# Two more tables by one-hot lookup, and every tile moved by ScalarE and VectorE, in a recommendation tower on one core

## The chip, the core and the metric

One core of a Trainium2 chip runs the whole program. The metric is the device time of one execution in microseconds; the kernel before took 125.8 us, the median of three runs (125.27 to 127.47). Engines are TensorE (PE), VectorE (DVE), ScalarE (ACT), GpSimd (POOL) and SyncE (SP), each with its own queue, which it works through in order; semaphores join the queues.

## The reference

For each of 512 samples 26 rows are looked up in 26 embedding tables, one by each of its ids (`e`, 26 x 128). With the sample's dense vector as field 0 that makes 27 fields of 128 numbers. The products of all pairs of different fields, the dense vector, and the dense vector once more go through two layers with bias and ReLU and one without:

```python
combined = concatenate([dense_output[:, None, :], e], axis=1)          # 512 x 27 x 128
interactions = einsum('bfd,bgd->bfg', combined, combined)              # 27 x 27 products
z = concatenate([dense_output, interactions[:, iu, ju]], axis=1)       # iu < ju: 351 pairs
h = concatenate([z, dense_output], axis=1)                             # 512 x 607
h = maximum(h @ W_top1 + b_top1, 0)                                    # 607 x 512
h = maximum(h @ W_top2 + b_top2, 0)                                    # 512 x 256
y = h @ W_top3                                                         # 512 x 1
```

All is float32. Fields 1, 13, 18, 20, 23, 24 and 26 have tables of 1000 rows; fields 12 and 21 have tables of 1250 rows. The largest table has 125000 rows.

## The kernel before, in words

**Fields come in two ways.** Seven fields (`ONEHOT`) are looked up by matmul for all 512 samples at once. SyncE loads the whole table (`load_table`, a ring of four places), TensorE spreads the ids over partitions (`spread_ids`), VectorE and ScalarE compare them with the row numbers (L658, and L503 with L508 for the last `KA` = 2 blocks of 125 rows), ScalarE rounds the table to `high` (L548), VectorE subtracts it to get `low` (L666), and TensorE sums the one-hot products of both (`look_up`, L346). A table of 1000 rows has 8 blocks, so 16 matmuls; one of 1250 rows would have 10. ScalarE then writes the found column into `CT` (`rows_found`), the array that holds all fields transposed.

The other 19 fields are gathered by GpSimd with one indirect DMA for each field and tile of 128 samples (L270), 76 in all, tile by tile, group by group (`GROUPS`, six groups). The rows have two buffers: a gather of tile 2 or 3 waits for the transposes of that group two tiles earlier. TensorE transposes a group into one of two PSUM tiles `pT` (L324), and VectorE or ScalarE (`BY_ACT`) copies it to `CT` (`evacuate_group`). Tile 0's groups are interleaved with the tables by `FIRST_GROUPS`.

**Each tile then runs these steps.** `products` multiplies every sample's fields by each other in two sets of 64 samples, 128 instructions each (L366). ScalarE copies a set's blocks 13 to 26 to `MG` (`base_columns`), VectorE merges the others in by a mask (`merge`, L616). A move brings `MG` to `Z`, whose partitions match the weights. `layer1_dense` (L371) and `layer1_pairs` (L381) add up in PSUM; `hidden1`, `layer2` (L394), `hidden2`, `layer3` (L402) and `result` (L640) follow. The engines share work in pairs: VectorE takes the first half of layer 1 and half of layer 2, ScalarE the second.

**The moves.** Tiles 0 and 1 (`BY_DMA` = 2) are moved by 16 DMAs each on SyncE's queue (L243), once both sets are merged. In tiles 2 and 3 ScalarE and VectorE each make 8 copies for each set (`move_merged`; ScalarE at L485, VectorE at L607 or L603). The last set of copies of a quadrant covers two blocks, the others four.

**Order is written out by hand**, in one list of calls for each engine. `layer1(t)` waits on `y_ready`, since layer 3's row lies in the PSUM bank of layer 1's blocks (`pY`). For the last tile layer 1 has places of its own (`last_blocks`). There layer 2 and 3 of tile 2 stand behind the products of tile 3, and the second half of tile 3's move stands behind `hidden2(2)`.

Of the kernel before, what the change touches and what calls it, by code (L numbers as in the profile page):

```python
# [19 lines left out]
ONEHOT = [1, 13, 18, 20, 23, 24, 26]  # L20
NOH = len(ONEHOT)
PT = 125
ROWS = {1: 1000, 13: 1000, 18: 1000, 20: 1000, 23: 1000, 24: 1000, 26: 1000}
# [9 lines left out]
GROUPS = [[2, 3, 4], [5, 6, 7, 8], [9, 10, 11, 12], [14, 15, 16, 17], [19, 21], [22, 25]]  # L33
# [43 lines left out]
def dlrm_tower(nc, dense, ids, ids_by_table, tables, w1, b1, w2, b2, w3, out):  # L77
# [3 lines left out]
    with ctx:  # L81
# [25 lines left out]
        w1s = sb("w1s", [P, HID1])  # L107
# [29 lines left out]
        last_blocks = [pS[:, 0, 0:P], pT[0][:, 0, :], pS[:, 1, 0:P], pT[1][:, 0, :]]  # L137
# [44 lines left out]
        z_in = [sem(f"z_in{t}") for t in range(BY_DMA)]  # L182
# [17 lines left out]
        def _(sp):  # L200
# [107 lines left out]
        def _(pe):  # L308
# [77 lines left out]
            def layer2(t):  # L386
# [3 lines left out]
                for k0, ready in ((0, h1_dve), (2, h1_act)):  # L390
                    pe.wait_ge(ready, t + 1)
                    for m in range(M2):
                        for k in (k0, k0 + 1):
                            last = nc.tensor.matmul(pH[m][:, 2, :], w2_sb[:, k, m * P:(m + 1) * P], h1[t % 2][:, k, :],  # L394
# [352 lines left out]
```

## Time and profile before

| What | Value |
|---|---|
| median of three runs | 125.8 us (125.27 to 127.47) |
| the profiled execution's own time | 124.36 us |
| its span | 122.6 us |
| TensorE busy / weight load busy | 96.2 us (78%) / 78.1 us (64%) |
| VectorE / ScalarE / GpSimd busy | 62.3 / 57.5 / 74.3 us |
| mean granted clock of TensorE | 0.916 |

The busy times are sums over stages of different kinds, and a wait names only what came last. The trace is read along the time axis: the tables to 42 us, then tiles 1 to 3 one behind another. The clock is given as a share of 2.4 GHz; 0.50 is 1.2 GHz.

### The profile page before, as it was taken

To read this page: it belongs to the slowest core of one execution; us is meant where nothing else is said; L and a number is where in the kernel's file an instruction comes from. 1 tells how busy PE (TensorE), PEld (TensorE's weight loads), DVE (VectorE), ACT (ScalarE), POOL (GpSimd) and SP (SyncE) were. 2 spreads that over 40 slices of the span, in tenths; PEclk is the share of its full clock that TensorE was granted. 3 is DMA by queue.
4 is the path that set the end of the run, shared out by engine and by line. 5 is a ranking of instruction groups with operands and counts; after the bars stand their busy time and mean duration, and the time that the engine had idled before them with its cause. 6 is when DMAs were issued, how large, how long until landed. Compare 5 with 4: busy or idle time off the path is not lost.

```text
span 122.6 us, 3516 instructions
## 1 busy us (share of the span) xinstructions
PE 96.2 (78%) x1480; PEld 78.1 (64%) x1480; DVE 62.3 (51%) x121; ACT 57.5 (47%) x104; POOL 74.3 (61%) x87
## 2 busy tenths in 40 slices
PE   4959999999999876439669877996343985699793
PEld 4637677686688565318659737875333984596790
DVE  5889999999999801610171050112168133155211
ACT  4497999799899221620110510232179024166121
POOL 4678787777877877878787777778787840000000
PEclk9999999999999999955579999999997699559999
DMA  3999999785494221323222331212121210000000
GB/s 56 232 237 223 215 201 178 197 224 140 121 319 96 64 71 48 79 65 85 70 70 67 78 78 46 64 43 68 44 70 43 70 43 0 5 5 0 0 0 1
DMA packets 8571, 11.39 MB, mean 93 GB/s; under 512 B 4096, under 2 KB 5888, under 8 KB 8544
## 3 DMA queue, kind: packets, MB, share of 16 engines
q1 hardware_dynamic: 6124, 6.19, 21.6%
q0 software_dynamic: 2432, 4.99, 15.6%
q8 instruction: 11, 0.18, 0.6%
q14 instruction: 4, 0.03, 0.1%
HBM read 10.70 MB, written 0.00 MB: 87 GB/s over the span
## 4 chain that ended last, share of the span: by engine, by line
PE 31%; POOL 30%; issue 16%; SPq 8%; ACT 6%; DMA 5%; DVE 3%; POOLq 0%
POOL rows L270 30%; PE pS L366 10%; PE pS L381 9%; SPq L243 8%; PE pS L394 6%; ACT Z L485 3%; PE pT L324 2%; DMA rows<-in_tbl_dram,ids_sb 2%; DMA ids_sb<-in_ids_dram 2%; ACT CT L485 2%; PE pT L381 1%; DMA Z<-MG 1%; PE pS L371 1%; DVE Z L603 1%; PE pS L402 1%
## 5 line engine op out<-in xcount | busy, mean ns | idle before, releaser
L270 POOL DMA_INDIRECT rows<-in_tbl_dram,ids_sb x76 | 73.0, 961 | 24.3 <-issue 22.2
L658 DVE TENSOR_TENSOR onehot<-row_f,pS 125x1536 fp32r<-125x1536 f32 x14 | 23.9, 1746 | 0.6 <-PE pS L333 0.6
L366 PE MATMUL pS<-CT 128*32 128x27 f32 x1024 | 15.4, 212 | 9.2 <-issue 5.2
L381 PE MATMUL pS<-Z,w1z 128*128 128x128 f32 x112 | 16.5, 294 | 7.1 <-ACT Z L485 3.7
L366 PEld LDWEIGHTS pS<-CT 128*32 128x32 f32 x1024 | 13.5, 128 | 12.0 <-issue 9.9
L381 PEld LDWEIGHTS pS<-Z,w1z 128*128 128x128 f32 x112 | 14.9, 207 | 7.9 <-DVE Z L607 3.8
L346 PE MATMUL pS<-onehot,high 125*128 125x512 f32 x56 | 16.0, 432 | 0.4 <-ACT high L485 0.4
L616 DVE COPY_PREDICATED MG<-mask,pS 128x208 f32<-128x208 int32 x8 | 3.0, 381 | 25.9 <-ACT MG L485 23.1
L324 PE MATMUL pT<-ident,rows 128*128 128x128 f32 x76 | 12.5, 291 | 3.9 <-DVE CT L603 2.5
L346 PE MATMUL pS<-onehot,low 125*128 125x512 f32 x56 | 14.0, 393 | 0.0
L485 ACT COPY CT<-pT 128x512 f32<-128x512 f32 (+1 forms) x12 | 11.1, 926 | 5.8 <-PE pT L324 5.8
L346 PEld LDWEIGHTS pS<-onehot,high 125*128 125x128 f32 x56 | 11.0, 208 | 3.3 <-ACT high L485 0.8
L324 PEld LDWEIGHTS pT<-ident,rows 128*128 128x128 f32 x76 | 8.5, 145 | 7.2 <-issue 4.2
L529 ACT ACTIVATE h<-pS,b_sb 128x128 f32<-128x128 f32 x7 | 2.2, 364 | 23.0 <-PE pS L381 18.8
L485 ACT COPY MG<-pS 128x224 f32<-128x224 f32 x8 | 2.8, 345 | 21.0 <-PE pS L366 21.0
L603 DVE COPY CT<-pT 128x384 f32<-128x384 f32 (+2 forms) x12 | 10.0, 833 | 4.7 <-PE pT L324 4.6
L346 PEld LDWEIGHTS pS<-onehot,low 125*128 125x128 f32 x56 | 10.4, 188 | 2.4 <-DVE low L666 0.2
L666 DVE TENSOR_TENSOR low<-tab,high 125x256 fp32r<-125x256 f32 x28 | 10.0, 417 | 0.4 <-ACT high L485 0.4
L394 PE MATMUL pS<-h,w_sb 128*128 128x128 f32 x64 | 9.4, 307 | 0.8 <-ACT h L529 0.8
L394 PEld LDWEIGHTS pS<-h,w_sb 128*128 128x128 f32 x64 | 8.7, 218 | 1.3 <-issue 0.8
L503 ACT ACTIVATE away<-pS,row_f 125x512 f32<-125x512 f32 x14 | 8.8, 682 | 1.5 <-PE pS L336 1.5
L485 ACT COPY CT<-pS 128x512 f32<-128x512 f32 x7 | 7.5, 1073 | 3.4 <-PE pS L346 2.8
(47 smaller groups left out, 83.6 us busy)
## 6 DMA issues: line engine op xcount, KB each, us to landing
tab<-in_tbl_dram SPq DMA_DIRECT2D x7, 480.0 KB
rows<-in_tbl_dram,ids_sb POOLq DMA_INDIRECT x76, 2.8
w1x<-in_W_top_dram SPq DMA_DIRECT2D x2, 256.0 KB, 6.2
w_sb<-in_W_top_dram SPq DMA_DIRECT2D x1, 512.0 KB, 10.6
Z<-MG SPq DMA_DIRECT2D x24, 16.0 KB
w1z<-in_W_top_dram SPq DMA_DIRECT2D x14, 26.0 KB
dense_sb<-in_r_dense_output_dram SPq DMA_DIRECT2D x1, 256.0 KB, 4.6
w1z<-in_W_top_dram SPq DMA_DIRECT2D x16, 4.0 KB
```

Of the source, the lines that this page charges most:

```text
L243: sp.dma_start(Z[t % 2][PAD * j:PAD * (j + 1), s, 0:n, :], MG[t % 2][PAD * s:PAD * (s + 1), KZ * j:KZ * j + n, :]).then_inc(z_in[t], 16)
L270: pool.indirect_dma_start(out=rows[t % 2][:, PLACE[f], :], out_offset=None, in_=tables[f - 1][:, :], in_offset=bass.IndirectOffsetOnAxis(a ...
L324: last = nc.tensor.transpose(pT[i % 2][:, n, :], rows[t % 2][:, PLACE[f], :], ident[:, :])
L346: last = nc.tensor.matmul(pF[i % 2], part[:, i % 2, k * DIM:(k + 1) * DIM], onehot[:, i % 2, k, :], start=(part is high and k == 0), stop= ...
L366: last = nc.tensor.matmul(gram_bank(t, r)[PAD * s:PAD * (s + 1), :, q], sample, sample[:, 0:FIELDS], start=True, stop=True)
L381: last = nc.tensor.matmul(layer1_block(t, m), w1z[:, k, m * P:(m + 1) * P], Z[t % 2][:, :, k, :], start=False, stop=(k == KZ - 1))
L394: last = nc.tensor.matmul(pH[m][:, 2, :], w2_sb[:, k, m * P:(m + 1) * P], h1[t % 2][:, k, :], start=(k == 0), stop=(k == M1 - 1))
L485: return nc.scalar.copy(dst, src)
L503: last = nc.scalar.activation(away[:, a, :], pJ[i % 2][0:PT, :], ACT.Abs, bias=rows_of(i)[:, k:k + 1], scale=-1.0)
L603: return nc.vector.tensor_copy(dst, src)
L658: nc.vector.tensor_tensor(onehot[:, i % 2, ks, :], rows_of(i)[:, ks, None].to_broadcast(shape), pI[i % 2][0:PT, None, :].to_broadcast(shap ...
L666: last = nc.vector.tensor_tensor(low[:, i % 2, cols], tab[:, i % TABS, cols], high[:, i % 2, cols].bitcast(fp32), ALU.subtract)
```

## The change

Fields 12 and 21 join the fields looked up by matmul, third and sixth in the order, and leave the gathers: nine tables (two of ten blocks), 17 gathered fields, 68 gathers, five groups. The DMA moves of tiles 0 and 1 are gone: ScalarE and VectorE move tiles 0, 1 and 2 as whole tiles (8 copies on each engine, twice as wide), and only tile 3 by sets. `layer1_pairs` waits for both engines' moves in every tile. `w1s` lies in the place of `w1x`'s first part. Transposes are placed differently between the layers. Layer 2 and 3 of tile 2 stand ahead of the products of tile 3, the dense part of layer 1 of tile 3 too, and each half of tile 3 is copied, merged and moved before the next. Layer 1's last blocks, layer 2 and layer 3 of tile 3 have other places in PSUM.

```diff
-ONEHOT = [1, 13, 18, 20, 23, 24, 26]
+ONEHOT = [1, 13, 12, 18, 20, 21, 23, 24, 26]
-GROUPS = [[2, 3, 4], [5, 6, 7, 8], [9, 10, 11, 12], [14, 15, 16, 17], [19, 21], [22, 25]]
+GROUPS = [[2, 3], [4, 5, 6, 7], [8, 9, 10, 11], [14, 15, 16, 17], [19, 22, 25]]
-FIRST_GROUPS = {2: (0,), 3: (1,), 4: (2,), 5: (3,), 6: (4, 5)}
-BY_ACT = (False, True, False, True, False, True)
-BY_DMA = 2
+FIRST_GROUPS = {2: (0,), 3: (1,), 4: (2,), 5: (3,), 6: (4,)}
+BY_ACT = (False, True, False, True, False)
-        w1s = sb("w1s", [P, HID1])
+        w1s = w1x[:, 0, :]
-        last_blocks = [pS[:, 0, 0:P], pT[0][:, 0, :], pS[:, 1, 0:P], pT[1][:, 0, :]]
+        last_blocks = [pS[:, i, 0:P] for i in (0, 4, 1, 5)]
+        def layer2_block(t, m):
+            return pT[m][:, 2, :] if t == TILES - 1 else pH[m][:, 2, :]
+        def layer3_row(t):
+            return pT[0][0:1, 3, :] if t == TILES - 1 else pY
@@ sync
-            sp.wait_ge(z_zero, 2)
-            for t in range(BY_DMA):
-                sp.wait_ge(merged, SETS * (t + 1))
-                for s in range(QUADS):
-                    for j in range(QUADS):
-                        n = min(KZ, BLOCKS - KZ * j)
-                        sp.dma_start(Z[t % 2][PAD * j:PAD * (j + 1), s, 0:n, :],
-                                     MG[t % 2][PAD * s:PAD * (s + 1), KZ * j:KZ * j + n, :]).then_inc(z_in[t], 16)
@@ moves
+        def moves_done(t):
+            return t + 1 if t < TILES - 1 else TILES - 1 + SETS
-        def move_merged(copy, quadrants, t, r, done):
-            q0 = r * PER_SET
+        def move_merged(copy, quadrants, t, samples, done):
             for s in quadrants:
                 for j in range(QUADS):
                     n = min(KZ, BLOCKS - KZ * j)
-                    dst = Z[t % 2][PAD * j:PAD * j + FIELDS, s, 0:n, q0:q0 + PER_SET]
-                    last = copy(dst, MG[t % 2][of_quadrant(s), KZ * j:KZ * j + n, q0:q0 + PER_SET])
+                    dst = Z[t % 2][PAD * j:PAD * j + FIELDS, s, 0:n, samples]
+                    last = copy(dst, MG[t % 2][of_quadrant(s), KZ * j:KZ * j + n, samples])
@@ tensor, layer1_pairs
-                if t < BY_DMA:
-                    pe.wait_ge(z_in[t], 16 * QUADS * QUADS)
-                else:
-                    pe.wait_ge(z_dve, SETS * (t - BY_DMA + 1))
-                    pe.wait_ge(z_act, SETS * (t - BY_DMA + 1))
+                pe.wait_ge(z_dve, moves_done(t))
+                pe.wait_ge(z_act, moves_done(t))
@@ tensor, order
             products(1)
-            transposes(2, 0)
             layer1(0)
+            transposes(2, 0)
             transposes(2, 1)
             layer2(0)
             layer3(0)
+            layer1(1)
             transposes(2, 2)
-            layer1(1)
             transposes(2, 3)
             layer2(1)
             layer3(1)
-            for g in range(4, NG):
-                transposes(2, g)
+            transposes(2, 4)
             products(2)
             transposes(3, 0)
             transposes(3, 1)
             layer1(2)
-            for g in range(2, NG):
-                transposes(3, g)
-            products(3)
+            transposes(3, 2)
             layer2(2)
+            transposes(3, 3)
             layer3(2)
+            transposes(3, 4)
             pe.wait_ge(merged, SETS * t)
+            pe.wait_ge(y_ready, t)
             for m in range(M1):
                 layer1_dense(t, m)
+            products(t)
             for m in range(M1):
                 layer1_pairs(t, m)
-            pe.wait_ge(y_ready, t)
             layer2(t)
             layer3(t)
@@ scalar, order
             groups(1, range(NG))
+            act.wait_ge(z_zero, 2)
+            move(0, 0, 1)
             base_columns(1, 0)
             base_columns(1, 1)
-            groups(2, (0,))
+            move(1, 0, 1)
             hidden1(0)
-            groups(2, (1,))
+            groups(2, (0, 1))
             hidden2(0)
-            groups(2, (2,))
             hidden1(1)
-            groups(2, (3,))
+            groups(2, (2, 3))
             hidden2(1)
...
-            move(2, 0)
-            move(2, 1)
+            move(2, 0, 1)
             groups(3, (0, 1))
             hidden1(2)
-            groups(3, range(2, NG))
-            base_columns(3, 0)
-            base_columns(3, 1)
-            move(3, 0)
+            groups(3, (2,))
             hidden2(2)
-            t = TILES - 1
-            move(t, 1)
+            groups(3, (3, 4))
+            for r in range(SETS):
+                base_columns(3, r)
+                move(3, r, r)
@@ vector, order: as on ScalarE, with merge in the place of base_columns, and
             groups(1, range(NG))
+            move(0, 0, 1)
+            pad(2)
+            pad(3)
             merge(1, 0)
             merge(1, 1)
-            pad(2)
-            pad(3)
+            move(1, 0, 1)
...
             hidden2(2)
+            groups(3, (3,))
             result(2)
+            groups(3, (4,))
```

## Rows read from the trace of the kernel before

**Rows 1.** The page, the chain that ended last, by engine.

```profile
PE 31%; POOL 30%; issue 16%; SPq 8%; ACT 6%; DMA 5%; DVE 3%; POOLq 0%
```

**Rows 2.** VectorE in order of time (start us, us, engine line op), table stage.

```profile
20.45 3.40 DVE L658 TENSOR_TENSOR onehot<-row_f,pS 125x1536 fp32r<-125x1536 f32 x2
23.77 1.43 DVE L666 TENSOR_TENSOR low<-tab,high 125x256 fp32r<-125x256 f32 x4
25.12 3.41 DVE L658 TENSOR_TENSOR onehot<-row_f,pS 125x1536 fp32r<-125x1536 f32 x2
...
38.71 1.42 DVE L666 TENSOR_TENSOR low<-tab,high 125x256 fp32r<-125x256 f32 x4
```

**Rows 3.** TensorE in order of time, end of tables to products of tile 1.

```profile
40.23 2.07 PE L346 MATMUL pS<-onehot,low 125*128 125x512 f32 x8
43.40 2.78 PE L366 MATMUL pS<-CT 128*32 128x27 f32 x184 [1.10 <-ACT CT L485]
...
48.28 0.98 PE L324 MATMUL pT<-ident,rows 128*128 128x128 f32 x7
...
51.97 0.41 PE L324 MATMUL pT<-ident,rows 128*128 128x128 f32 x2 [0.80 <-DVE CT L603]
53.79 0.69 PE L324 MATMUL pT<-ident,rows 128*128 128x128 f32 x2 [1.41 <-DMA rows<-in_tbl_dram,ids_sb]
55.25 3.26 PE L366 MATMUL pS<-CT 128*32 128x27 f32 x162 [0.77 <-ACT CT L485]
```

**Rows 4.** The page's costliest groups (busy, mean ns, idle before), the gathers.

```profile
L270 POOL DMA_INDIRECT rows<-in_tbl_dram,ids_sb x76 | 73.0, 961 | 24.3 <-issue 22.2
```

**Rows 5.** SyncE's DMA issues in order of time, the moves.

```profile
49.25 23.92 SPq L243 DMA_DIRECT2D Z<-MG  x32
```

**Rows 6.** TensorE in order of time, 74 us to the last layers.

```profile
74.35 1.16 PE L381 MATMUL pS<-Z,w1z 128*128 128x128 f32 x8 [1.65 <-DMA Z<-MG]
...
79.57 2.05 PE L394 MATMUL pS<-h,w_sb 128*128 128x128 f32 x16 [0.28 <-ACT h L529]
...
83.99 1.96 PE L366 MATMUL pS<-CT 128*32 128x27 f32 x145 [0.94 <-ACT CT L485]
87.79 1.39 PE L366 MATMUL pS<-CT 128*32 128x27 f32 x111 [1.84 <-issue]
...
93.97 2.05 PE L381 MATMUL pS<-Z,w1z 128*128 128x128 f32 x8 [3.66 <-ACT Z L485]
...
103.35 2.71 PE L366 MATMUL pS<-CT 128*32 128x27 f32 x208 [0.88 <-ACT CT L485]
...
114.09 1.16 PE L381 MATMUL pS<-Z,w1z 128*128 128x128 f32 x8 [0.75 <-DVE Z L603]
```

**Rows 7.** ScalarE in order of time, from layer 1 of tile 1.

```profile
78.89 0.62 ACT L529 ACTIVATE h<-pS,b_sb 128x128 f32<-128x128 f32 x2 [7.49 <-PE pS L381]
...
89.52 0.34 ACT L485 COPY MG<-pS 128x224 f32<-128x224 f32 x1 [3.27 <-PE pS L366]
...
99.96 0.62 ACT L529 ACTIVATE h<-pS,b_sb 128x128 f32<-128x128 f32 x2 [5.06 <-PE pS L381]
...
108.29 0.34 ACT L485 COPY MG<-pS 128x224 f32<-128x224 f32 x1 [2.90 <-PE pS L366]
```

**Rows 8.** VectorE in order of time, a result and a merge.

```profile
82.50 0.28 DVE L640 COPY y<-pS 1x128 f32<-1x128 f32 x1 [0.93 <-PE pS L402]
...
89.90 0.38 DVE L616 COPY_PREDICATED MG<-mask,pS 128x208 f32<-128x208 int32 x1 [3.24 <-ACT MG L485]
```

**Rows 9.** Groups by form (busy us, mean ns, idle before), ScalarE's moves.

```profile
L485 ACT COPY Z<-MG 27x64 f32<-27x64 f32 x24 | 5.8, 241 | 0.3
...
L485 ACT COPY Z<-MG 27x32 f32<-27x32 f32 x8 | 1.7, 213 | 0.1
```

**Rows 10.** The page's slices of 3.07 us, granted clock in tenths.

```profile
PEclk9999999999999999955579999999997699559999
```

**Rows 11.** The page's costliest groups, the pair products on TensorE.

```profile
L366 PE MATMUL pS<-CT 128*32 128x27 f32 x1024 | 15.4, 212 | 9.2 <-issue 5.2
```

More of the change, by code:

```diff
@@ L181, in dlrm_tower @@
         z_zero = sem("z_zero")
-        z_in = [sem(f"z_in{t}") for t in range(BY_DMA)]
         z_dve = sem("z_dve")
@@ L393, in layer2 @@
                         for k in (k0, k0 + 1):
-                            last = nc.tensor.matmul(pH[m][:, 2, :], w2_sb[:, k, m * P:(m + 1) * P], h1[t % 2][:, k, :],
+                            last = nc.tensor.matmul(layer2_block(t, m), w2_sb[:, k, m * P:(m + 1) * P], h1[t % 2][:, k, :],
                                                     start=(k == 0), stop=(k == M1 - 1))
@@ L401, in layer3 @@
                     pe.wait_ge(ready, t + 1)
-                    last = nc.tensor.matmul(pY, w3_sb[:, k:k + 1], h2[:, k, :], start=(k == 0), stop=(k == M2 - 1))
+                    last = nc.tensor.matmul(layer3_row(t), w3_sb[:, k:k + 1], h2[:, k, :], start=(k == 0), stop=(k == M2 - 1))
                 last.then_inc(y_ps, 1)
@@ L512, in base_columns, with move @@
                 act.wait_ge(gram, SETS * t + r + 1)
-                if t >= BY_DMA:
-                    act.wait_ge(z_in[t - BY_DMA], 16 * QUADS * QUADS)
+                if t >= 2:
+                    act.wait_ge(z_dve, moves_done(t - 2))
                 copy(merged_columns(t, r, BLOCKS), gram_bank(t, r)[:, SHIFT:FIELDS, :]).then_inc(copied, 1)
-            def move(t, r):
-                act.wait_ge(merged, SETS * t + r + 1)
-                act.wait_ge(h1_ps, 2 * (t - 1))
-                move_merged(copy, BY_ENGINE[0], t, r, z_act)
+            def move(t, first, last):
+                act.wait_ge(merged, SETS * t + last + 1)
+                if t >= 2:
+                    act.wait_ge(h1_ps, 2 * (t - 1))
+                move_merged(copy, BY_ENGINE[0], t, slice(first * PER_SET, (last + 1) * PER_SET), z_act)
             def hidden1(t):
@@ L533, in hidden2 @@
                 act.wait_ge(h2_ps, M2 * (t + 1))
-                nc.scalar.activation(h2[:, 1, :], pH[1][:, 2, :], ACT.Relu, bias=b2_sb[:, 1:2]).then_inc(h2_act, 1)
+                nc.scalar.activation(h2[:, 1, :], layer2_block(t, 1), ACT.Relu, bias=b2_sb[:, 1:2]).then_inc(h2_act, 1)
             act.wait_ge(ident_ready, 1)
@@ L616, in merge, with move @@
                 nc.vector.copy_predicated(merged_columns(t, r, SHIFT), keep, gram_bank(t, r)[:, 0:SHIFT, :]).then_inc(merged, 1)
-            def move(t, r):
-                dve.wait_ge(merged, SETS * t + r + 1)
-                dve.wait_ge(h1_ps, 2 * (t - 1))
-                move_merged(copy if t == TILES - 1 else copy_one_port, BY_ENGINE[1], t, r, z_dve)
+            def move(t, first, last):
+                dve.wait_ge(merged, SETS * t + last + 1)
+                if t >= 2:
+                    dve.wait_ge(h1_ps, 2 * (t - 1))
+                move_merged(copy if t == TILES - 1 else copy_one_port, BY_ENGINE[1], t,
+                            slice(first * PER_SET, (last + 1) * PER_SET), z_dve)
             def hidden1(t):
@@ L634, in hidden2 @@
                 dve.wait_ge(h2_ps, M2 * t + 1)
-                nc.vector.tensor_scalar(h2[:, 0, :], pH[0][:, 2, :], b2_sb[:, 0:1], 0.0,
+                nc.vector.tensor_scalar(h2[:, 0, :], layer2_block(t, 0), b2_sb[:, 0:1], 0.0,
                                         ALU.add, ALU.max).then_inc(h2_dve, 1)
@@ L639, in result @@
                 dve.wait_ge(y_ps, t + 1)
-                nc.vector.tensor_copy(y[:, t * P:(t + 1) * P], pY).then_inc(y_ready, 1)
+                nc.vector.tensor_copy(y[:, t * P:(t + 1) * P], layer3_row(t)).then_inc(y_ready, 1)
             def pad(t):
@@ L690, in _ @@
             groups(1, range(NG))
+            move(0, 0, 1)
+            pad(2)
+            pad(3)
             merge(1, 0)
             merge(1, 1)
-            pad(2)
-            pad(3)
-            groups(2, (0,))
+            move(1, 0, 1)
             hidden1(0)
-            groups(2, (1,))
+            groups(2, (0, 1))
             hidden2(0)
             result(0)
-            groups(2, (2,))
             hidden1(1)
-            groups(2, (3,))
+            groups(2, (2, 3))
             hidden2(1)
             result(1)
-            groups(2, range(4, NG))
+            groups(2, (4,))
             merge(2, 0)
             merge(2, 1)
-            move(2, 0)
-            move(2, 1)
+            move(2, 0, 1)
             groups(3, (0, 1))
             hidden1(2)
-            groups(3, range(2, NG))
-            merge(3, 0)
-            merge(3, 1)
-            move(3, 0)
+            groups(3, (2,))
             hidden2(2)
+            groups(3, (3,))
             result(2)
-            move(3, 1)
-            t = TILES - 1
-            hidden1(t)
-            hidden2(t)
-            result(t)
+            groups(3, (4,))
+            for r in range(SETS):
+                merge(3, r)
+                move(3, r, r)
+            hidden1(3)
+            hidden2(3)
+            result(3)
 _INS = (["r_dense_output", "ids", "ids_by_table"] + [f"tbl_{i}" for i in range(TABLES)]
```

9 lines of the change are left out of this document (4 added, 5 removed).

## The prediction

> **What bounds the kernel now.** I read the chain of waits first, then the engines in order of time through its stages, then the granted clock. The chain [rows 1] is shared: GpSimd's gathers carry it early, TensorE and the handovers between engines later. In the table stage VectorE works without a pause: tables 3 and 4 start 4.67 us apart, 3.32 of it comparisons and 1.35 subtractions, and its last subtraction ends at 40.13 [rows 2]. TensorE's last `low` products run 0.10 later and the pair products of tile 0 start at 43.40 [rows 3]. So VectorE sets that stage. Then TensorE waits for gathers: tile 1's last two fields come only at 53.79, after 1.41 us of idle, and `products(1)` starts at 55.25 [rows 3]. A gather costs 0.96 us and its issue (73.0 + 24.3 us over 76), 1.28 us [rows 4]. Then the moves of tiles 0 and 1 hang on SyncE, whose 32 issues last from 49.25 to 73.17 [rows 5]; `layer1_pairs(1)` starts behind them at 74.35 [rows 6]. The rest is a chain of matmuls, copies and waits between them.
>
> **The two tables.** A table of 1250 rows has 10 blocks where the others have 8. ScalarE makes 2 blocks in either case, so VectorE compares 8 instead of 6, and subtracts 1280 columns instead of 1024. Neither width is in the trace. The lower bound is the cost of the present widths, 4.67 us a table; the upper one is cost in proportion to columns: 3.32 x 8/6 = 4.43, and 1.35 x 10/8 = 1.69, together 6.12 [rows 2]. I take the upper, since nearly all of a long instruction goes with its columns: two tables cost 12.2 us (at least 9.3). VectorE copies nine gathered fields in this stage before and after (3+4+2, then 2+4+3), which changes nothing. TensorE's 20 matmuls at 2.07/8 = 0.26 us [rows 3] are less than VectorE's 6.12, so they hide. ScalarE also keeps less than VectorE's period. SyncE's loads of 60 weight pieces now wait for `low` of five tables, not three, and end some 4 us later, before 42; their first reader comes after 70, so they cost nothing. `products(0)` starts at 43.40 + 12.24 = 55.64.
>
> **Gathers.** Eight fewer of them end GpSimd's queue 8 x 1.28 = 10.2 us earlier, by 68 x 1.28 + 4 = 91 [rows 4]. The 34 of tiles 0 and 1 are issued by 47.5, before the tables end, so the 1.41 us wait goes. Tile 3's last lands by 95 and is needed near 105. From here a gather delays nothing; what is late next is TensorE's chain itself.
>
> **The chain from there**, each price a distance between two rows. `products(0)` takes 48.28 - 43.40 = 4.88 [rows 3], to 60.52. Transposes of tile 1 go through two PSUM tiles and their copies: the fifth group came 51.97 - 48.28 = 3.69 after the first, and the products followed the last group by 55.25 - 53.79 = 1.46 [rows 3]; 5.15 together, to 65.67. `products(1)` at 4.88 ends at 70.55. Meanwhile ScalarE and VectorE move tile 0 behind their last copies, done by 68. Its copies are twice as wide as those of the trace: 128 elements, bounded by 241 ns (the 64 form) and 482 ns. From 32 to 64 elements a copy grew by 28 ns [rows 9], so I take 241 + 56 = 297 ns: six of these and two of 64 give 2.3 us a tile. VectorE's moves are as wide and start beside them, and the padding queued behind them ends before `merge(1, 0)` matters. Tile 1's move runs from 71.4 to 73.7 under `layer1(0)`. The 32 DMAs have no path left.
>
> `layer1(0)` is 0.22 of dense matmuls and 78.89 - 74.35 = 4.54 to ScalarE's first activation [rows 6, 7], 75.31. Then 0.68 to layer 2 [rows 6, 7], 2.93 to the copy of the result (82.50 - 79.57) [rows 6, 8], 0.32 for that copy, since `layer1(1)` waits on `y_ready` with nothing now between: 79.24. Six transposes of tile 2 hide in the 0.68. Tile 1 repeats 4.76 + 0.68 + 2.93, plus 0.1 for eight transposes: 87.71. Group 4 and `products(2)` follow by 83.99 - 82.50 = 1.49 [rows 6, 8]: 89.20. The products take 5.53 to ScalarE's second copy [rows 6, 7], 94.73, and 0.76 to the end of the merge [rows 7, 8], 95.49. Moving whole tiles starts only here, but costs 2.3 + 0.14 against two half moves of 1.9 each (six copies of 241 ns, two of 213, and their gaps) [rows 9]: `layer1_pairs(2)` starts at 97.96, 3.23 behind that copy instead of 4.45.
>
> Then 4.54, 0.68 and 2.93, and 0.1 for transposes set between layers 2 and 3, give 106.2. The result's copy and the group copy queued behind it on VectorE stand before `products(3)`: between 0.32 for the first alone and the 1.49 above; I take 1.3, as the transposes now precede the result while the copy is of three fields. That is 107.5. The four dense blocks, now ahead of the products, hide behind that copy. 108.29 - 103.35 = 4.94 to the second base copy [rows 6, 7], then 0.76, then eight half copies at 1.9 + 0.14: `layer1_pairs(3)` starts at 115.24. Layer 2 of tile 2 is no longer in this gap, but the gap now ends at the moves. Before, this point was 114.09 [rows 6], with 8.51 us of span behind it. The new span is 123.75 with no loss of clock beyond what the prices contain, against 122.6. The profiled execution lies 1.76 above its span: 125.5 against 124.36.
>
> **Clock.** Each digit of [rows 10] is a slice of 3.07 us, the clock in tenths of 2.4 GHz. It fell to half, 1.2 GHz, three times: from 52, after the broken work of tile 1's transposes; after 92, at the end of 3.66 us of idle [rows 6]; and from 104, after transposes with waits again. One idle of 1.84 us left it up [rows 6]. A fall before layer 1 cost (99.96 - 93.97) - 4.54 = 1.45 us [rows 6, 7]. The new chain has three places. The transposes of tile 1 still spread over 5.15 us; nearest to the stretch before 52: a fall. TensorE idles about 2.5 us before `layer1_pairs(2)`, nearer to 1.84 than to 3.66: none. It idles 2.9 us before `layer1_pairs(3)`, nearer to 3.66: a fall. Two falls are 2.9 us. Bounds are 0 and three falls, 4.35. The Trainium skill ("TensorE: Matmul & The Clock Gate", section "HAM oscillation — how this bites in real kernels") says that when each group of matmuls is followed by a long enough wait for its data, every next group starts at the half rate. The trace agrees in two of its gaps and not at 1.84 us; by that rule the sum would be the three-fall case below.
>
> **Forecast.** 125.5 + 2.9 = 128.4 us. The three runs shown lie 0.9 to 3.1 us above the profiled execution, the median 1.44. I add nothing for this, since part of it may be the same falls of clock. Against 125.8 it is 2.1% slower. Two per cent, some 2.5 us, is about what a measurement of this kernel can tell from no change.
>
> **Rivals.**
> *All three gaps fall*: 125.5 + 4.35 = 129.9. For it: 2.5 us is above every gap that kept the clock. Against: the middle gap is much shorter than 3.66. Chance 0.22.
> *The clock stays up before the last layer and in tile 1* (the other side): if the busy shares in these two stretches suffice, the sum is 125.5 with no fall and 127.0 with one, at most 1% above before. It decides at a gap somewhere between 1.84 and 3.66 us; the shorter transposing stretch (5.15 for 6.97) speaks for it. Chance 0.30.
> *The products' stops vanish.* TensorE stands still inside the pair products, once 1.84 us [rows 6], 5.2 us in all four [rows 11], waiting for nothing that the profile shows. If the new order, with TensorE waiting just ahead of them, lets them run through, 127.0 - 5.2 = 121.8, faster. Against: `products(2)` waited ahead of its start too and still stopped. Chance 0.10.
> *The tables cost less*: with 9.3 instead of 12.2 TensorE comes next: 20 matmuls of 0.26 [rows 3] are 5.2 a table, 10.4, so the sum is 126.6. It lies within the forecast's own spread. The forecast, with that spread of 1.2 us either way, has 0.38.
>
> The forecast's mass lies half above and half below 128.3, the 2% line. Slower: 0.19 + 0.22 and 0.05 of sources not named; faster: 0.10 and 0.02; the rest, 0.42, within. The range of 124.6 to 130.8 leaves out the vanished stops and some tail above.
>
> **What would show it.** `products(0)` near 55.6 and VectorE without idle up to 52.4 (tables). No SyncE issues after the weights, and gathers over by 91. `products(1)` near 65.7, `layer1(1)` near 79.2, `products(2)` near 89.2, `layer1_pairs(2)` 3.2 behind the second base copy, `products(3)` near 107.5, plus what falls add. Half clock in `products(1)` and in `layer1_pairs(3)`. The prediction is wrong if the tables end before 50, if a gather is awaited after 60, or if full clock holds from 60 on.

## The result and the profile after

The changed kernel takes 136.31 us (median of four runs, 135.25 to 137.72) against 125.56 us before: 1.084 times as long, 95% interval 1.072 to 1.095. I had forecast 128.4 us, in a range up to 130.8. A run more than 1.5% above the fastest of its kernel counts as slow: it stays in the medians given here and is left out of the ratios. The profiled execution took 135.25 us, its span is 133.4 us; the forecast's own sum of the span was 123.75 us, and 126.65 us with its two falls of the clock.

Four rows of the page of the changed kernel: the granted clock in slices of 3.33 us, the instruction queue with packets, MB and share, and two of the costliest groups (busy us, mean ns, idle before).

```profile
PEclk9999999999999999999955599999995589996589
...
q8 instruction: 12, 0.20, 0.6%
...
L267 POOL DMA_INDIRECT rows<-in_tbl_dram,ids_sb x68 | 66.5, 978 | 21.8 <-issue 20.4
...
L366 PE MATMUL pS<-CT 128*32 128x27 f32 x1024 | 13.1, 202 | 13.1 <-issue 9.5
```

The clock is at half in three stretches, from about 67, 100 and 121 us (the slices from 20, 30 and 36, counted from 0). [Rows 10] had three as well; the middle one, ahead of `layer1(2)`, was half as long, and the last lay under the products of tile 3 and not under its layer 1. The gathers shrank as forecast ([rows 4] is their row of before). The pair products' idle time that nothing in the profile explains grew from 5.2 us [rows 11] to 9.5.

VectorE in order of time, the third table, one of the two new ones of 1250 rows (start us, us).

```profile
14.87 4.48 DVE L656 TENSOR_TENSOR onehot<-row_f,pS 125x1536 fp32r<-125x1536 f32 x2
19.27 1.70 DVE L664 TENSOR_TENSOR low<-tab,high 125x320 fp32r<-125x320 f32 x4
```

Comparisons and subtractions of a wide table together take 21.31 - 14.87 less one group copy of about 0.45, so 6.0 us; I had said 6.12 from [rows 2].

TensorE in order of time from the first pair products; in brackets its idle time before the row and what ended it.

```profile
55.75 2.09 PE L366 MATMUL pS<-CT 128*32 128x27 f32 x142 [1.10 <-ACT CT L482]
59.10 1.70 PE L366 MATMUL pS<-CT 128*32 128x27 f32 x114 [1.25 <-issue]
...
65.57 2.05 PE L366 MATMUL pS<-CT 128*32 128x27 f32 x122 [0.98 <-DVE CT L599]
69.79 2.13 PE L366 MATMUL pS<-CT 128*32 128x27 f32 x128 [2.17 <-issue]
73.79 0.32 PE L366 MATMUL pS<-CT 128*32 128x27 f32 x6 [1.87 <-issue]
74.04 0.80 PE L371 MATMUL pS<-xT,w1x 128*128 128x128 f32 x2
...
84.29 0.49 PE L371 MATMUL pS<-xT,w1x 128*128 128x128 f32 x2 [0.37 <-DVE y L638]
...
94.20 2.15 PE L366 MATMUL pS<-CT 128*32 128x27 f32 x231 [1.09 <-DVE CT L599]
98.50 0.39 PE L366 MATMUL pS<-CT 128*32 128x27 f32 x25 [2.14 <-issue]
...
102.23 2.05 PE L378 MATMUL pS<-Z,w1z 128*128 128x128 f32 x8 [2.31 <-ACT Z L482]
...
114.60 1.38 PE L366 MATMUL pS<-CT 128*32 128x27 f32 x140
...
122.20 6.59 PE L378 MATMUL pS<-Z,w1z 128*128 128x128 f32 x32 [2.93 <-ACT Z L482]
```

`products(0)` starts at 55.75 (forecast 55.64) and `products(1)` at 65.57 (65.67). Then the sum breaks. `products(1)` runs 122 recorded matmuls, stands still for 2.17 us, runs 128, stands still for 1.87 us, and has 6 left: 8.47 us from its start to the first dense matmul at 74.04, where I had put the 4.88 of `products(0)` [rows 3]. In the kernel before `products(1)` had one stop, of 0.94 us, behind its 162 matmuls; this row of that kernel follows the last of [rows 3]:

```profile
59.44 1.77 PE L366 MATMUL pS<-CT 128*32 128x27 f32 x94 [0.94 <-issue]
```

The idle of 2.31 us ahead of `layer1_pairs(2)` and of 2.93 us ahead of `layer1_pairs(3)` is about as long as I had put it (2.5 and 2.9).

ScalarE's activations of layer 1 and second base copies of the same kernel, in order of time.

```profile
80.19 0.63 ACT L527 ACTIVATE h<-pS,b_sb 128x128 f32<-128x128 f32 x2 [2.89 <-PE pS L378]
...
98.96 0.35 ACT L482 COPY MG<-pS 128x224 f32<-128x224 f32 x1 [3.09 <-PE pS L366]
...
109.28 0.62 ACT L527 ACTIVATE h<-pS,b_sb 128x128 f32<-128x128 f32 x2 [6.14 <-PE pS L378]
...
119.31 0.35 ACT L482 COPY MG<-pS 128x224 f32<-128x224 f32 x1 [0.64 <-PE pS L366]
```

Layer 1 of tile 2 takes 109.28 - 102.23 = 7.05 us to the activation, of tile 3 128.62 - 122.20 = 6.4 us for its pair matmuls alone. [Rows 6] and [rows 7] had 4.54 at full clock and 5.99 behind a fall.

### The profile page after: what moved, and what is told of

The parts are those of the page before. It is cut to its first block, busy times and chain, and to the rows that moved or that the text cites. A ratio compares the mean times of both kernels' runs of the same rounds, so it can differ in the third digit from the quotient of the medians.

```text
span 133.4 us, 3602 instructions
## 1 busy us (share of the span) xinstructions
PE 107.1 (80%) x1516; PEld 86.1 (65%) x1516; DVE 77.4 (58%) x142; ACT 67.1 (50%) x118; POOL 67.9 (51%) x80
## 4 chain that ended last, share of the span: by engine, by line
PE 44%; DVE 28%; issue 17%; ACT 9%; POOL 1%; POOLq 0%; ACTq 0%; DVEq 0%
DVE onehot L656 16%; PE pS L378 15%; PE pS L366 10%; DVE low L664 8%; PE pS L391 4%; PE pS L371 4%; ACT Z L482 3%; DVE CT L599 3%; PE pS L346 3%; PE pT L324 3%; PE pT L404 2%; PE pT L391 1%; PE pS L399 1%; ACT away L500 1%; ACT h L527 1%
## 5 line engine op out<-in xcount | busy, mean ns | idle before, releaser
L267 POOL DMA_INDIRECT rows<-in_tbl_dram,ids_sb x68 | 66.5, 978 | 21.8 <-issue 20.4
L656 DVE TENSOR_TENSOR onehot<-row_f,pS 125x1536 fp32r<-125x1536 f32 (+1 forms) x18 | 32.9, 1867 | 0.5 <-PE pS L333 0.5
L378 PE MATMUL pS<-Z,w1z 128*128 128x128 f32 x128 | 22.5, 340 | 5.2 <-ACT Z L482 5.2
L378 PEld LDWEIGHTS pS<-Z,w1z 128*128 128x128 f32 x128 | 21.3, 255 | 5.5 <-DVE Z L599 3.0
L346 PE MATMUL pS<-onehot,high 125*128 125x512 f32 x76 | 21.7, 429 | 0.7 <-DVE onehot L656 0.5
L599 DVE COPY CT<-pT 128x256 f32<-128x256 f32 (+2 forms) x12 | 9.8, 820 | 8.4 <-PE pT L324 8.4
L664 DVE TENSOR_TENSOR low<-tab,high 125x256 fp32r<-125x256 f32 (+1 forms) x36 | 13.4, 436 | 0.4 <-ACT high L482 0.4
L482 ACT COPY Z<-MG 27x128 f32<-27x128 f32 (+2 forms) x40 | 10.5, 262 | 2.2 <-DVE MG L612 1.8
L482 ACT CAST high<-tab 125x1024 fp32r<-125x1024 f32 (+1 forms) x9 | 10.0, 1108 | 0.8 <-DMA tab<-in_tbl_dram 0.8
L505 ACT ACTIVATE onehot<-away 125x1024 fp32r<-125x1024 f32 x9 | 9.6, 1061 | 0.3
```

Of the source, the lines that this page charges most:

```text
L267: pool.indirect_dma_start(out=rows[t % 2][:, PLACE[f], :], out_offset=None, in_=tables[f - 1][:, :], in_offset=bass.IndirectOffsetOnAxis(a ...
L346: last = nc.tensor.matmul(pF[i % 2], part[:, i % 2, k * DIM:(k + 1) * DIM], onehot[:, i % 2, k, :], start=(part is high and k == 0), stop= ...
L378: last = nc.tensor.matmul(layer1_block(t, m), w1z[:, k, m * P:(m + 1) * P], Z[t % 2][:, :, k, :], start=False, stop=(k == KZ - 1))
L482: return nc.scalar.copy(dst, src)
L505: nc.scalar.activation(onehot[:, i % 2, n - KA:n, :], away[:, :, :], ACT.Relu, bias=1.0, scale=-1.0).then_inc(onehot_act, 1)
L599: return nc.vector.tensor_copy(dst, src)
```

## The experiments

The ratios are to the kernel before, run on the same chip; the changed kernel's is 1.084. Wherever matmuls are added, nothing reads their results.

**The tables alone.** The kernel before with nine tables (their row counts, five groups and `w1s` in `w1x`'s place with them) and its old moves and order:

```diff
-ONEHOT = [1, 13, 18, 20, 23, 24, 26]
+ONEHOT = [1, 13, 12, 18, 20, 21, 23, 24, 26]
-GROUPS = [[2, 3, 4], [5, 6, 7, 8], [9, 10, 11, 12], [14, 15, 16, 17], [19, 21], [22, 25]]
+GROUPS = [[2, 3], [4, 5, 6, 7], [8, 9, 10, 11], [14, 15, 16, 17], [19, 22, 25]]
```

> The kernel before with the tables' part of the change alone: nine tables, 17 gathered fields in five groups, w1s in w1x's place; the DMA moves of tiles 0 and 1 and the old order stay. Theory T (tables): products(0) starts at 55.7 instead of 43.4, and as the gathers that the old order waited for would have come in time anyway but for two short waits, most of the 12.2 us arrives at the end: 1.06 to 1.10 of the time before, so 133 to 138 us, and the moves by DMA still cost about 10 us of SyncE issue for each of two tiles on the path. Rival G (gathers): the wait for tile 1's and tile 3's last fields was what the old order hung on, so that eight fewer gathers pay much of it back: then under 1.04.

Measured: 1.118 (1.103 to 1.132), 139.4 us, 13.4 us over the kernel before and above my band: all of the 12.2 us arrives. Its `products(1)` stops at 122 and 250 matmuls too, for 1.94 and 0.47 us. Two rows of TensorE in its profile, at the first pair products and at layer 1 of tile 1:

```profile
56.84 2.09 PE L366 MATMUL pS<-CT 128*32 128x27 f32 x142 [1.10 <-ACT CT L485]
...
88.80 1.86 PE L381 MATMUL pS<-Z,w1z 128*128 128x128 f32 x8 [1.94 <-DMA Z<-MG]
```

Besides the later start there is the wait for tile 1's DMA moves, 1.94 us, as before the change. The gathers paid nothing back; rival G is out.

**The rest of the change alone.** The changed kernel with the seven tables and six groups of before:

```diff
-ONEHOT = [1, 13, 12, 18, 20, 21, 23, 24, 26]
+ONEHOT = [1, 13, 18, 20, 23, 24, 26]
```

> The changed kernel with the seven tables, 19 gathered fields and six groups of the kernel before; moves by ScalarE and VectorE and the new order stay. Theory T (tables): the two tables cost 12.2 us ahead of products(0), and what the rest of the change gives is hidden behind them. Then products(0) starts at 43.4 again, tile 3's last gather lands at 101.2 and decides when products(3) starts (about 102.5), and the kernel takes 121 to 125.5 us, level with the kernel before or up to 3% faster. Rival: the new order and moves cost time themselves (layer 2 and 3 of tile 2 ahead of the last products, waits on y_ready); then it is slower than 127.

Measured: 0.980 (0.973 to 0.987), 123.55 us. The same again, with more executions:

> The kernel with seven tables and the change's moves and order once more, now in five rounds: 0.975 to 0.985 of the kernel before, if the first comparison (0.98) holds.

Measured: 0.993 (0.988 to 0.999), 124.07 us. So it gains about 1% or 2%; my band was too narrow, as two comparisons on two chips gave intervals that do not meet. GpSimd's last gather and TensorE behind it, in the first of the two profiles:

```profile
98.48 0.94 POOL L267 DMA_INDIRECT rows<-in_tbl_dram,ids_sb  x1 [0.30 <-issue]
```

```profile
101.01 0.69 PE L324 MATMUL pT<-ident,rows 128*128 128x128 f32 x2 [1.99 <-DMA rows<-in_tbl_dram,ids_sb]
101.50 1.92 PE L371 MATMUL pS<-xT,w1x 128*128 128x128 f32 x8
103.34 2.56 PE L366 MATMUL pS<-CT 128*32 128x27 f32 x175
107.20 0.89 PE L366 MATMUL pS<-CT 128*32 128x27 f32 x81 [1.29 <-issue]
111.02 6.22 PE L378 MATMUL pS<-Z,w1z 128*128 128x128 f32 x32 [2.93 <-ACT Z L484]
```

TensorE waits 1.99 us for the last gather at 101.01 and starts `products(3)` at 103.34, where the kernel before stood too [rows 6]. With seven tables the last gather decides, and the earlier layers of tiles 0 and 1 gain little.

**Eight tables.**

```diff
+ONEHOT = [1, 13, 12, 18, 20, 23, 24, 26]
+GROUPS = [[2, 3, 4], [5, 6, 7, 8], [9, 10, 11], [14, 15, 16, 17], [19, 21], [22, 25]]
```

> The change's moves and order with eight tables, field 12 looked up and field 21 gathered: 18 gathered fields in six groups. One table of 1250 rows costs 6.1 us ahead of products(0) (49.5 instead of 43.4) and takes 4 gathers, 5 us, off GpSimd's queue (tile 3's last fields by about 96). With seven tables the last gather decides when products(3) starts (103.3), with nine the chain does (114.6). Theory T: with eight the chain still decides, products(3) starts at 107 to 109, so the kernel is 3 to 5 us slower than with seven tables, about 1.01 to 1.03 of the kernel before. Rival G: gathers bind as much as tables, products(3) starts before 103.3 and this is the fastest of the three.

Measured: 1.029 (1.015 to 1.044), 128.36 us, and `products(3)` starts at 108.35. With the new order seven, eight and nine tables stand at 0.98 to 0.99, 1.03 and 1.08: each table added costs 4.5 to 7 us. In the profiles of seven and eight both `products(0)` (44.47 and 49.49) and `products(3)` come 5.0 us later, so the gathers that a table takes away give nothing back. Theory T holds.

**Where a block of instructions ends.** The queue row of the page after shows 12 packets with 0.20 MB, about 16 KB each. In the changed kernel one of them starts in the window from 66.0 to 67.4 us (packets, MB, share):

```profile
q8 instruction: 1, 0.02, 4.3%
```

It takes 4.3% of 16 engines' 1.4 us, 0.96 us, and as it starts behind 67.3 it ends inside the first stop of `products(1)`, which begins at 67.62 and ends at 69.79. The distance to the second stop is 128 recorded matmuls. With a weight load to each these are 256 instructions. The Trainium skill ("Runtime: NRT & Kernel Launch", section "Instruction fetch mechanics") says that an engine's instructions are refilled in blocks of 16 KiB, 256 instructions, and that crossing from one to the next costs little, mostly hidden. The trace agrees on the block, and not on the cost: here 128 recorded matmuls run in 2.13 us (the row at 69.79), with a stop of 2.17 us ahead of them and one of 1.87 us behind. To test it I moved the ends of blocks. First in the kernel before, whose stop in `products(1)` came after 162 matmuls [rows 3]. A block then also ended at 34, and there TensorE ran on without a stop. The edit adds 40 recorded matmuls ahead:

```diff
             spread_ids(1)
+            for _ in range(20):
+                nc.tensor.matmul(pT[0][0:PAD, 0, 0:FIELDS], ident[:, 0:PAD], ident[:, 0:FIELDS], start=True, stop=True)
             pe.wait_ge(dense_in, 16)
```

> The kernel before with 20 tiny matmuls (32 x 27 outputs, nothing reads them) in TensorE's idle time ahead of the dense transposes at about 6 us. They cost no time of their own, but shift where blocks of instructions end by 40 recorded matmuls, so that in products(1) of this kernel they end at about 122 and 250 instead of 34 and 162. Theory S: products(1) gets a second stop, its 6.2 us from start to ScalarE's second base copy become about 8.4, and the kernel loses about 2 us although it does nothing else. Theory R: no difference, 6.2 us and 1.00.

Its `products(1)` on TensorE:

```profile
55.32 2.43 PE L366 MATMUL pS<-CT 128*32 128x27 f32 x122 [0.77 <-ACT CT L487]
59.24 2.24 PE L366 MATMUL pS<-CT 128*32 128x27 f32 x128 [1.48 <-issue]
63.24 0.32 PE L366 MATMUL pS<-CT 128*32 128x27 f32 x6 [1.76 <-issue]
```

The stops sit at 122 and 250, to the matmul, and ScalarE's second base copy comes at 63.62 instead of 61.45: 8.3 us from the start, as theory S said. At the end little arrives: 1.006 (1.000 to 1.012), 127.11 us, less than my 2 us. The stage's loss is shown; that it costs the kernel 2 us is not.

Then in the changed kernel, with four warm-up matmuls fewer:

```diff
-WARM_UP = 5
+WARM_UP = 1
```

> The changed kernel with one warm-up matmul in place of five: 16 TensorE instructions fewer ahead of everything, no data touched. Theory S (supply): TensorE's instructions come in blocks of 16 KB, the pair products use a block up faster than the next comes, and whether such a stage has one stop or two depends on where in it a block ends. In the changed kernel products(1) ends its first block after 122 of 256 recorded matmuls and the second after 250. With 8 recorded matmuls fewer ahead, these become 2 and 130: one stop there instead of two, and the time from the start of products(1) to ScalarE's second base copy falls from 8.60 us to about 6.4; products(0), (2) and (3) keep one stop each. The kernel gains 1.5 to 3 us. Theory R (neighbours): the two stops come from what runs beside products(1), the moves of tile 0 and the gathers; the 8.60 us stay, and so does the time.

```profile
66.54 2.28 PE L366 MATMUL pS<-CT 128*32 128x27 f32 x130 [0.98 <-DVE CT L599]
70.17 2.17 PE L366 MATMUL pS<-CT 128*32 128x27 f32 x126 [1.35 <-issue]
...
73.46 0.37 PE L371 MATMUL pS<-xT,w1x 128*128 128x128 f32 x1 [0.62 <-issue]
...
83.97 0.49 PE L371 MATMUL pS<-xT,w1x 128*128 128x128 f32 x2 [0.37 <-DVE y L638]
```

The first stop moved to 130 and the second out of the products, into the dense matmuls of layer 1 (0.62 us): 5.7 us instead of 8.5 to the end of the products. `layer1(1)` follows in the last row. Yet the ratio is 1.076 (1.069 to 1.084), and `layer1(1)` starts at 83.97 instead of 84.29. The stage started 1 us later, the new place of the stop cost 0.6, and the clock was at half until 77 in both, so more of layer 1 ran at half clock and gave the rest back. The second part of my expectation, a gain of 1.5 to 3 us, is not borne out: the two ratios differ by 0.8 points, about 1 us, and their intervals overlap.

**The clock in two gaps.**

```diff
             transposes(3, 1)
+            for _ in range(9):
+                nc.tensor.matmul(pS[:, 2, :], high[:, 0, 0:DIM], onehot[:, 0, 0, :], start=True, stop=True)
             layer1(2)
...
             products(t)
+            for _ in range(11):
+                nc.tensor.matmul(pT[1][:, :, :].rearrange("p f b -> p (f b)"), high[:, 0, 0:DIM], onehot[:, 0, 0, :], start=True, stop=True)
             for m in range(M1):
                 layer1_pairs(t, m)
```

> The changed kernel with matmuls whose results nobody reads in two gaps of TensorE: 9 of 512 columns ahead of layer1(2) (2.2 us at full clock, where it idled 2.3) and 11 between products(3) and layer1_pairs(3) (2.6 us, where it idled 2.9). Theory C (clock): the falls to 1.2 GHz at about 101 and 121 follow from these gaps; with the gaps filled the clock stays up, layer1(2) takes 4.5 instead of 7.05 us to ScalarE's first activation and layer1_pairs(3) 3.9 instead of 6.6, so the kernel gains about 5 us. Rival: the clock falls for another reason (the pair products ahead of both gaps are too thin a work, as half clock held through products(1)), then the falls stay and the kernel gains nothing or loses up to 0.5 us.

The clock in slices, and TensorE at the two layers:

```profile
PEclk9999999999999999999999559999999999999999
```

```profile
103.07 1.13 PE L378 MATMUL pS<-Z,w1z 128*128 128x128 f32 x8 [0.21 <-ACT Z L486]
...
122.01 3.73 PE L378 MATMUL pS<-Z,w1z 128*128 128x128 f32 x32
```

Both falls are gone, ScalarE's activation of tile 2 follows at 107.58, 4.51 us behind the first row, and tile 3's pair matmuls take 3.7 us instead of 6.4. The ratio is 1.048 (1.040 to 1.056), 133.56 us, 3.6 points below the changed kernel and 2.9 below `warm1`, measured on the same chip. So the two falls cost some 3.6 to 4.5 us at the end, a little less than the 5.2 us that the trace of the changed kernel lost behind them.

With the third place filled too, and the blocks kept where they were by four warm-up matmuls fewer:

```diff
             for g in range(NG):
                 transposes(1, g)
+                for _ in range((0, 2, 0, 2, 4)[g]):
+                    nc.tensor.matmul(pS[:, 5, :], high[:, 0, 0:DIM], onehot[:, 0, 0, :], start=True, stop=True)
             products(1)
```

> The changed kernel with the two gaps filled as in the earlier run, and besides 8 matmuls of 512 columns that nobody reads spread over the transposes of tile 1 (2 after the second group, 2 after the fourth, 4 after the fifth), with one warm-up matmul instead of five so that blocks of instructions end at the same places. Theory C (clock): the remaining fall, in products(1) and layer1(0), goes away; layer1(0) takes 4.8 instead of 6.1 us from its first matmul to ScalarE's activation and the kernel gains about 1.3 us over the run with two gaps filled, while the two stops in products(1) (together about 3.9 us) stay. Rival: the stops themselves are idle time enough to bring the clock down, then the fall stays where it is and nothing is gained.

```profile
66.86 1.76 PE L366 MATMUL pS<-CT 128*32 128x27 f32 x122
70.56 2.21 PE L366 MATMUL pS<-CT 128*32 128x27 f32 x128 [1.94 <-issue]
74.29 0.32 PE L366 MATMUL pS<-CT 128*32 128x27 f32 x6 [1.52 <-issue]
...
77.27 1.91 PE L378 MATMUL pS<-Z,w1z 128*128 128x128 f32 x8
...
101.92 3.50 PE L463 MATMUL pS<-onehot,high 125*128 125x512 f32 x9
```

The stops stay (1.94 and 1.52 us), and so does half clock, from about 70 us, near the end of the first stop: pair blocks of layer 1 take 1.91 us instead of 1.06. Later the filler ahead of `layer1(2)` ran slowly itself, 3.50 us for nine, and delayed the layer. The ratio is 1.076 (1.053 to 1.099), no gain and rather a loss. The rival stands as far as one profile can say: work in the transposes did not help while TensorE stood still twice in the stage behind them.

**Stop and clock together.** The two gaps are filled as before. In the third place there are now 31 tiny matmuls instead of the 8 wide ones, and five warm-up matmuls again, so that blocks end at about 60 and 188:

```diff
             for g in range(NG):
                 transposes(1, g)
+                for _ in range((0, 10, 0, 10, 11)[g]):
+                    nc.tensor.matmul(pS[0:PAD, 5, 0:FIELDS], ident[:, 0:PAD], ident[:, 0:FIELDS], start=True, stop=True)
             products(1)
```

> The changed kernel (nine tables) with the two gaps filled as before, and 31 tiny matmuls (32 x 27 outputs, nobody reads them) in TensorE's idle time among the transposes of tile 1. They shift the ends of instruction blocks in products(1) from 122 and 250 to about 60 and 188 of 256. Theory S plus C: products(1) has one stop, its 8.6 us to ScalarE's second base copy become about 6, and as less idle time lies there, the half clock in products(1) and layer1(0) goes or ends sooner; the kernel then gains 2.5 to 4 us over the one with two gaps filled (ratio about 1.02), which is the sum of my forecast without falls of the clock (125.5). Rival: as when one stop was taken away before, half clock eats it: no gain at the end, ratio 1.045.

```profile
PEclk9999999999999999999999999999999999999999
```

```profile
67.39 2.80 PE L366 MATMUL pS<-CT 128*32 128x27 f32 x188 [0.20 <-DVE CT L605]
71.56 0.94 PE L366 MATMUL pS<-CT 128*32 128x27 f32 x68 [1.37 <-issue]
...
81.37 0.49 PE L371 MATMUL pS<-xT,w1x 128*128 128x128 f32 x2 [0.37 <-DVE y L644]
...
99.07 1.13 PE L378 MATMUL pS<-Z,w1z 128*128 128x128 f32 x8 [0.20 <-ACT Z L488]
...
116.68 3.81 PE L378 MATMUL pS<-Z,w1z 128*128 128x128 f32 x32 [0.19 <-ACT Z L488]
```

One stop of 1.37 us at 188, 5.0 us for the stage, and full clock throughout this profile. The block that ended at 60 brought no stop. The ratio is 1.027 (1.015 to 1.039), 127.37 us, and the span 125.1, where my sum for full clock was 123.75. But it had two changes in one place, so I put the ends of blocks back with 33 more tiny matmuls at 6 us, 128 recorded ones in all:

> The changed kernel with the two gaps filled and the 31 tiny matmuls among tile 1's transposes, and 33 more of the same kind in TensorE's idle time at 6 us. Together the tiny matmuls are 128 recorded ones, a whole block of instructions, so in products(1) the blocks end again after 122 and 250 of 256. Theory S (supply): the second stop in products(1) comes back and the kernel loses what the shift had given, about 2 to 4 us against the one with 31 (ratio 1.04 to 1.05). Rival: the 31 tiny matmuls helped as work that holds the clock up, whatever the block ends; then the ratio stays at about 1.027.

```profile
PEclk9999999999999999999999559999996899999999
```

```profile
66.21 1.76 PE L366 MATMUL pS<-CT 128*32 128x27 f32 x122 [0.20 <-DVE CT L607]
70.17 1.91 PE L366 MATMUL pS<-CT 128*32 128x27 f32 x128 [2.21 <-issue]
73.90 0.32 PE L366 MATMUL pS<-CT 128*32 128x27 f32 x6 [1.82 <-issue]
```

With the same filling work the stops are back at 122 and 250 (2.21 and 1.82 us), the clock is at half from about 72 to 79, and the kernel takes 133.0 us, 1.050 (1.031 to 1.070). The profiled execution took 133.26 us; the ratio rests on two others, of 131.03 and 132.75. The loss follows the ends of blocks, not the filler. The shift without the two gaps filled:

> The changed kernel with the 31 tiny matmuls among tile 1's transposes alone, no gap filled. Theory S: products(1) has one stop; what it gains at products(1) to layer1(0) (5 us in the profile of the run with both) arrives at the end but for a chance fall of the clock, and the two falls ahead of layer 1 of tiles 2 and 3 stay: ratio 1.05 to 1.065 against 1.084 for the changed kernel. Rival: as with one warm-up matmul, nothing arrives: 1.076 to 1.084.

Its four executions spread from 129.77 to 134.86 us, too far for a ratio, so how much of the second stop reaches the end by itself stays open. Its profile shows something else, at the first pairs of layer 1 of tile 2:

```profile
104.62 1.13 PE L378 MATMUL pS<-Z,w1z 128*128 128x128 f32 x8 [2.28 <-ACT Z L484]
```

Behind an idle of 2.28 us eight pair matmuls take 1.13 us, full clock. In the changed kernel they took 2.05 us behind 2.31 us.

**Better than both.** Seven tables, the change's moves and order, and the 11 matmuls ahead of `layer1_pairs(3)`:

> The kernel with seven tables and the change's moves and order, and 11 matmuls of 512 columns that nobody reads between products(3) and layer1_pairs(3), where TensorE idled 2.93 us. Theory C (clock): layer1_pairs(3) falls from 6.2 to about 3.8 us and the kernel gains 2.4 us over that one: about 0.96 of the kernel before. Rival: as the pair products ahead are thin work at half clock (it fell at 99 there during waits for gathers), the fillers themselves run at half clock, take 5 us instead of 2.6 and delay the layer: no gain or a loss of up to 2 us.

Measured: 0.976 (0.940 to 1.013), 122.18 us. TensorE at the filler and the layer:

```profile
108.49 2.82 PE L477 MATMUL pT<-onehot,high 125*128 125x512 f32 x11
111.64 3.81 PE L378 MATMUL pS<-Z,w1z 128*128 128x128 f32 x32 [0.34 <-ACT Z L486]
```

Again with more executions, beside the one without:

> The same with 11 matmuls that nobody reads ahead of layer1_pairs(3), in five rounds. Theory C (clock): layer1_pairs(3) took 3.81 us with them and 6.22 without, so the kernel is 1.5 to 2.4 us faster than the one without: 0.955 to 0.97 of the kernel before. Rival: what the clock gives is lost to the fillers' own end (layer1_pairs(3) started 0.6 us later in the profile): then it is level with the one without, 0.98.

Measured: 0.980 (0.972 to 0.989), 121.85 us, against 0.993 without the filler on the same chip. Of the 2.4 us of layer 1 some 1.3 points, 1.6 us, arrive; the ratio is worse than the band I gave, by the 1% by which the one without was.

**The fall in the kernel before.**

```diff
             transposes(3, 1)
+            for _ in range(13):
+                nc.tensor.matmul(pS[:, 2, :], high[:, 0, 0:DIM], onehot[:, 0, 0, :], start=True, stop=True)
             layer1(2)
```

> The kernel before with 13 matmuls of 512 columns that nobody reads ahead of layer1(2), in the 3.66 us in which TensorE idled. The clock should stay up and layer1(2) take 4.5 instead of 6.0 us to ScalarE's activation. Theory G (gathers next): the 1.45 us end at tile 3's last gather, which lands at 101.2 whatever TensorE does, and the kernel gains nothing (0.995 to 1.00). Rival: the transposes of tile 3 waited on their copies and not on gathers, and the 1.45 us arrive at the end (0.988).

Measured: 0.996 (0.990 to 1.002). That is inside what theory G allows and outside the rival's 0.988 by little. In its profile the pairs of layer 1 of tile 2 run at full clock, so in the old kernel a fall ahead of `layer1(2)` was nearly free. That tile 3's last gather is what took the gain is not shown: TensorE's last wait ahead of `products(3)` there is for ScalarE's copy (0.88 us), as in [rows 6].

## Why the prediction was wrong

**The two tables: right.** 12.35 us at `products(0)`, by bound and proportion from [rows 2]. The runs with seven, eight and nine tables show that they decide the sign.

**The gathers: right.** TensorE waits for none behind 50 us, and the old order with nine tables got nothing back from them.

**The moves, the widths, the order: right within 0.3 us a step, but for 0.77 in `products(2)`.** From `layer1(1)` at 84.29 to `products(2)` at 94.20 the sum has 9.96 and the trace 9.91; from the base copy at 98.96 to the pairs at 102.23 it has 3.23 and the trace 3.27; the move of a tile takes 2.33, as I had it. The gain of this part showed with seven tables, 1 to 2%.

**The price of `products(1)`: wrong, by 3.6 us.** The step that failed is "`products(1)` at 4.88". I took the price of `products(0)` for it and gave no reason. In the kernel before `products(1)` itself took 59.44 + 1.77 - 55.25, about 5.9 us, at half clock, so 1 us was there to be read. It had a stop of unknown cause, and I named the stops of all four only as a thing that might vanish. They could also double, and did: the change moved the ends of instruction blocks to 122 and 250 of 256, so that a stage that had one stop got two. `both_same` and the shifted kernel before show it. Of the 3.6 us the second stop is 1.87.

It was bad luck too. In the profiles here a block that ended within the first 111 matmuls of a stage never stopped TensorE (in `warm1` the 239 of `products(2)` run in one piece, though a block ends 128 before their end), one that ended at 121 stopped it for 0.27 us (`products(2)` with eight tables), and those at 122 for 1.5 to 2.2. So a stage of 256 gets two stops only when its first block ends at about 121 to 128: 8 places of 128, as an estimate. The change hit one of them.

**The falls of the clock: wrong in number and size, by 3.7 us.** I had two at 1.45 us, 2.9. Against full clock the trace lost 1.4 us in `layer1(0)` (80.19 - 74.04 = 6.15 for 4.76), 2.5 in `layer1(2)` and 2.7 from `layer1_pairs(3)` to the end (133.4 - 122.2 = 11.2 for 8.51), 6.6 in all. The first step that failed is "nearer to 1.84 than to 3.66: none": the clock fell at about 100.6, within the idle of 2.31 us. The length of an idle alone does not decide, as `tiny_only` kept full clock behind 2.28 us in the same place. There the stop inside `products(2)` came after 169 matmuls and not after 231, so more work lay between it and the idle; that this made the difference is not shown. The second step that failed is the price. In the kernel before the clock was at half only until about 97 (the slice from 95.0 to 98.1 has 0.6 [rows 10]), the first 3 us of layer 1; in the changed kernel it was at half from before 102.23 to about 107.6 (the slice from 106.7 has 0.8), more than 5 us of it. The mean granted clock of the whole kernel hardly changed (0.916 before, 0.910 after); what changed is which matmuls ran at half. With the two gaps filled their two terms went. The rule of the Trainium skill that I weighed ("TensorE: Matmul & The Clock Gate", section "HAM oscillation — how this bites in real kernels"), a group of matmuls behind a long wait starts at the half rate, agrees with the two falls ahead of layer 1 (idles of 2.31 and 2.93 us). It does not account for the first one, at about 66.6 us, ahead of which no idle in the transposes was longer than 0.98 us. By it I had 129.9, still too low by the price of each fall.

The other differences are 0.77 less for `products(2)`, 0.3 more ahead of `products(3)`, and 0.1 or 0.2 elsewhere. With 3.6 + 3.7 - 0.5 they make the 6.8 us between 126.65 and 133.4.

**The median.** I added nothing for the 1.44 us between the profiled execution and the median. The changed kernel's median lies 1.06 above its own profiled execution; that is nearly all of the rest of the miss.

**The rivals.** *All three gaps fall* came true in kind, at more than its price. *The stops vanish* had the right object and the wrong direction; the range had no room above for it, and that was the fault of the range.

## What to carry to other kernels

A stage that is looked up or copied on the critical path pays its full width; shortening a queue that nobody waits for pays nothing, however many issues it drops. Where a stage sends small TensorE instructions as fast as here (128 matmuls with their loads in 2.1 us), look for stops with no releaser and count the instructions between them. Then work out where the ends of blocks fall in the stage after the edit, since any instruction added or dropped ahead of it moves them. Price a fall of the clock by full against half in the whole layer behind it, not by the one instance in the trace, and try to fill the gap with matmuls that nobody reads: here two fillings were worth 3% to 4%.

## What the hardware showed that I had not expected

Four warm-up matmuls fewer at 2 us move the stops at 70 us by 8 recorded matmuls, and take the second out of its stage. The stops in `products(1)` lay at exactly 122 and 250 recorded matmuls in four kernels that differed elsewhere (the changed one, the kernel before with 20 tiny matmuls, the one with three gaps filled, and the one with 64 tiny matmuls). With the same filling work the profiled clock stayed up throughout when one stop was moved away (1.027), and fell behind the first stop when both were put back (1.050). So stops can bring the clock down, as far as one pair of profiles shows it. In the changed kernel itself they did not: there the clock fell at about 66.6, a microsecond ahead of the first stop, and what brought it down is not shown.
